# A quantized feed-forward stage that loads its own rows and multiplies in bfloat16 parts

## The edit

`load_pass` and the last `store_pass` are gone, with the SBUF tensor of all rows; the pass reads `after_cross` and writes `out` itself, in groups and half groups. The int8 weights are cast to bfloat16, in which they are exact. Each float32 operand `x` and `hidden` is split into three bfloat16 parts, and each product becomes three, accumulated in PSUM: ScalarE copies the first and second part, VectorE (for `x`) or GpSimd (for `hidden`) makes the first rest, and GpSimd the third part. The down products of group g - 1 run between the units of group g, one row after every second unit, and the norm runs in halves of two rows.

```diff
-            x_tokens = Memory(nc, inner, "layer1").sbuf("x_tokens", [SEQ, BATCH, DIM])
-            load_pass(nc, "reload", x_tokens, after_cross)
-            quantized_ffn_pass(nc, x_tokens, ident, minus_half, ap["L1_ffn_w_gate"], ...
-            store_pass(nc, "result", x_tokens, out)
+        quantized_ffn_pass(nc, after_cross, out, ident, minus_half, ap["L1_ffn_w_gate"], ...
...
+        def unit_back(g, u, p, back):
+            if u >= back:
+                return g, u - back, p
+            if number(g) and g == 0:
+                return None
+            return g - 1, FT + u - back, 1 - p
...
             @block.sync
+                def step(g, p, j):
+                    if not number(g) or g + 2 < GROUPS:
+                        load_rows(g + 2, p)
+                    if not number(g) or g >= 2:
+                        store(g - 2, 1)
+                    if not number(g) or g >= 1:
+                        store(g - 1, 0)
+                    if not number(g) or g + 1 < GROUPS:
+                        load_residual(g + 1, 1 - p)
...
             @block.gpsimd
+                def x_low(g, p):
+                    pool.wait_ge(x_second, g + 1)
+                    nc.gpsimd.tensor_tensor(out=x_parts[p][:, 2, :, :], in0=x_rest[:, :, :], in1=x_parts[p][:, 1, :, :],
+                                            op=ALU.subtract).then_inc(x_third, 1)
+                def hidden_less(g, u, p):
+                    pool.wait_ge(hidden_first, FT * g + u + 1)
...
+                    nc.gpsimd.tensor_tensor(out=hidden_rest[:, u % SLOTS, :], in0=hidden[:, u % SLOTS, :],
+                                            in1=hidden_parts[p][:, 0, u, :], op=ALU.subtract).then_inc(hidden_rest_ready, 1)
+                def hidden_low(g, u, p):
+                    pool.wait_ge(hidden_second, FT * g + u + 1)
+                    nc.gpsimd.tensor_tensor(out=hidden_parts[p][:, 2, u, :], in0=hidden_rest[:, u % SLOTS, :],
+                                            in1=hidden_parts[p][:, 1, u, :], op=ALU.subtract).then_inc(hidden_third, 1)
...
+                def step(g, p, j):
+                    for u in range(FT):
+                        one, two = unit_back(g, u, p, 1), unit_back(g, u, p, 2)
+                        if one:
+                            hidden_less(*one)
+                        if two:
+                            hidden_low(*two)
+                        if u == 1 and (not number(g) or g >= 2):
+                            power(g - 2, 1)
+                        if u == 5 and (not number(g) or g >= 1):
+                            power(g - 1, 0)
+                        if u == 6 and (not number(g) or g < LAST_GROUP):
+                            x_low(g + 1, 1 - p)
...
             @block.scalar
+                def step(g, p, j):
                     for u in range(FT):
                         gate_tanh(g, u)
+                        one, two = unit_back(g, u, p, 1), unit_back(g, u, p, 2)
+                        if one:
+                            hidden_high(*one)
+                        if two:
+                            hidden_middle(*two)
+                        if not number(g) or g < LAST_GROUP:
+                            if u == 3:
+                                x_high(g + 1, 1 - p)
+                            if u == 5:
+                                x_middle(g + 1, 1 - p)
...
             @block.tensor
+                def gate_up(g, u, p):
+                    if u == 0:
+                        pe.wait_ge(x_third, g + 1)
+                    if not number(g) or g >= 1 or u >= 2:
                         pe.wait_ge(hidden_ready, FT * g + u - 1)
+                    for w, ps in ((gate_w, gate_ps), (up_w, up_ps)):
                         for k in range(KD):
+                            for n in range(N_X):
+                                last = nc.tensor.matmul(ps[:, u % 2, 0:TOK], w[:, k, u * 128:(u + 1) * 128],
+                                                        x_parts[p][:, n, k, :], start=(k == 0 and n == 0),
+                                                        stop=(k == KD - 1 and n == N_X - 1))
...
+                def down(g, r, p):
+                    if r == 0:
+                        pe.wait_ge(hidden_third, FT * (g + 1))
+                    if r % HALF == 0:
+                        after(pe, summed, 2 * g - 1 + r // HALF if not number(g) or g >= 1 else 0)
                     for u in range(FT):
+                        for n in range(N_X):
+                            last = nc.tensor.matmul(out_ps[0:SEQ, r // HALF, (r % HALF) * DIM:(r % HALF + 1) * DIM],
+                                                    hidden_parts[p][:, n, u, r * SEQ:(r + 1) * SEQ], down_w[:, u, :],
+                                                    start=(u == 0 and n == 0), stop=(u == FT - 1 and n == N_X - 1))
...
+                def step(g, p, j):
+                    for u in range(FT):
+                        gate_up(g, u, p)
+                        if u == 2 and (not number(g) or g < LAST_GROUP):
+                            turn_x(g + 1, 1 - p, j + p)
+                        if u % 2 and (not number(g) or g >= 1):
+                            down(g - 1, u // 2, 1 - p)
+                turn_x(0, 0, 0)
+                pe.wait_ge(weights_ready, 2)
+                pe.wait_ge(down_ready, 1)
+                group_range(pe, step)
+                for r in range(GROUP):
+                    down(LAST_GROUP, r, LAST_GROUP % 2)
...
             @block.vector
+                def step(g, p, j):
+                    chain.begin(links_before(g))
+                    for u in range(FT):
+                        hide(g, u)
+                        if not number(g) or g >= 2:
+                            if u == 0:
+                                moments(g - 2, 1, p, j - 1)
+                            if u == 2:
+                                scale_rows(g - 2, 1)
+                        if not number(g) or g >= 1:
+                            if u == 4:
+                                moments(g - 1, 0, 1 - p, j - 1 + p)
+                            if u == 6:
+                                scale_rows(g - 1, 0)
+                        if u == 4 and (not number(g) or g < LAST_GROUP):
+                            x_less(g + 1, 1 - p)
```

More of the change, by code:

```diff
@@ L681, in _ @@
                 dve.wait_ge(x_new, BATCH)
[L684 to L695, removed]
 def store_pass(nc, prefix, x_tokens, out):
@@ L1058, in quantized_ffn_pass @@
         down_scale = mem.sbuf("down_scale", [SEQ, DIM])
-        x_rows = mem.sbuf("x_rows", [SEQ, GROUP, DIM])
-        x_t = mem.sbuf("x_t", [128, KD, TOK])
+        x_rows = [mem.sbuf(f"x_rows{p}", [SEQ, GROUP, DIM]) for p in range(2)]
+        x_res = [mem.sbuf(f"x_res{p}", [SEQ, GROUP, DIM]) for p in range(2)]
+        x_parts = [mem.sbuf(f"x_parts{p}", [128, N_X, KD, TOK], BF16) for p in range(2)]
+        x_rest = mem.sbuf("x_rest", [128, KD, TOK])
         tanh_g = mem.sbuf("tanh_g", [128, 2, TOK])
         gated = mem.sbuf("gated", [128, 2, TOK])
[L1063 to L1068, removed]
+        hidden = mem.sbuf("hidden", [128, SLOTS, TOK])
+        hidden_rest = mem.sbuf("hidden_rest", [128, SLOTS, TOK])
+        hidden_parts = [mem.sbuf(f"hidden_parts{p}", [128, N_X, FT, TOK], BF16) for p in range(2)]
+        total = [mem.sbuf(f"total{h}", [SEQ, HALF, DIM]) for h in range(2)]
+        result = [mem.sbuf(f"result{h}", [SEQ, HALF, DIM]) for h in range(2)]
+        stats = mem.sbuf("stats", [SEQ, HALF, 6])
+        mean_var = mem.sbuf("mean_var", [SEQ, HALF, 2])
+        var_eps = mem.sbuf("var_eps", [SEQ, HALF])
+        rstd = mem.sbuf("rstd", [SEQ, HALF])
         gate_ps = mem.psum("gate_ps", [128, 2, BANK])
@@ L1073, in quantized_ffn_pass, with number, group_range @@
         xt_ps = mem.psum("xt_ps", [128, KD, BANK])
-        weights_in, weights_ready, scales_ready = mem.sem("weights_in"), mem.sem("weights_ready"), mem.sem("scales_ready")
+        gate_in, up_in, down_in, scales_in = mem.sem("gate_in"), mem.sem("up_in"), mem.sem("down_in"), mem.sem("scales_in")
+        rows_in = [mem.sem(f"rows_in{p}") for p in range(2)]
+        res_in = [mem.sem(f"res_in{p}") for p in range(2)]
+        stored = [mem.sem(f"stored{h}") for h in range(2)]
+        weights_ready, down_ready, scales_ready = mem.sem("weights_ready"), mem.sem("down_ready"), mem.sem("scales_ready")
         dve_chain_sem = mem.sem("dve_order")
-        rows_ready, xt_done, xt_ready = mem.sem("rows_ready"), mem.sem("xt_done"), mem.sem("xt_ready")
+        xt_done, x_first, x_rest_ready = mem.sem("xt_done"), mem.sem("x_first"), mem.sem("x_rest_ready")
+        x_second, x_third = mem.sem("x_second"), mem.sem("x_third")
         gate_up_done, tanh_ready, hidden_ready = mem.sem("gate_up_done"), mem.sem("tanh_ready"), mem.sem("hidden_ready")
+        hidden_first, hidden_rest_ready = mem.sem("hidden_first"), mem.sem("hidden_rest_ready")
```

(182 more changed lines are left out.)

71 lines of the change are left out of this document (39 added, 32 removed).

## The program it belongs to

```python
def _qmatmul(x, w_int8, scale):
    y = jnp.einsum('bsh,ho->bso', x, w_int8.astype(x.dtype))
    return y * scale
gate = jax.nn.silu(_qmatmul(x, w_gate, s_gate))     # 256 -> 1024
up = _qmatmul(x, w_up, s_up)                        # 256 -> 1024
fuse = gate * up
return _qmatmul(fuse, w_down, s_down)               # 1024 -> 256
...
x = _layernorm(x + _L1_ffn_ref(x, L1_ffn_w_gate, ...), axis=-1)
```

## Where the time went without the edit

| what | us |
|---|---|
| time before, median of 3 runs (3688.02 to 3696.42) | 3691.74 |
| the profiled execution, its own time | 3688.82 |
| its span | 3687.1 |
| TensorE busy in the span (88%) | 3229.7 |
| VectorE busy (63%) | 2324.7 |
| ScalarE busy (45%) | 1644.4 |
| GpSimd busy (31%) | 1156.4 |
| from the issue of the reload (3293.94) to the end of the span | 393.2 |

### Its profile

How to read it: one execution, slowest core, us unless ns; L and a number is a source line. 1 busy time by engine, 2 the same in 40 slices (tenths; PEclk the granted TensorE clock), 3 DMA queues, 4 the chain that set the end, 5 groups by cost and what they waited for, 6 DMA issues and landing times. The chain is left out here.

```text
span 3687.1 us, 103085 instructions
## 1 busy us (share of the span) xinstructions
PE 3229.7 (88%) x36960; PEld 2252.7 (61%) x36960; DVE 2324.7 (63%) x4102; ACT 1644.4 (45%) x3210; POOL 1156.4 (31%) x1864
## 2 busy tenths in 40 slices
PE   5999699989859988897999589999999999968896
PEld 4777455555535555554777357777777777745554
DVE  3665588888835445543455278888888888843442
ACT  2554555555401101011444257777777777741110
POOL 1222466676700000000111234545445444420000
PEclk9999799999979999998999789999999999988998
DMA  1000677777620000000000367787877878730001
GB/s 50 1 0 1 146 195 195 196 195 191 161 88 1 0 0 0 0 0 14 2 0 0 80 145 178 176 181 171 180 175 176 180 171 181 175 98 3 0 0 36
DMA packets 193535, 344.79 MB, mean 94 GB/s; under 512 B 35580, under 2 KB 148880, under 8 KB 185744
## 3 DMA queue, kind: packets, MB, share of 16 engines
q1 hardware_dynamic: 193436, 343.47, 38.9%
HBM read 261.41 MB, written 81.79 MB: 93 GB/s over the span
## 5 line engine op out<-in xcount | busy, mean ns | idle before, releaser
L2303 DVE TENSOR_REDUCE cross_part_max<-cross_max_ps 100x2 f32<-100x960 f32 (+1 forms) x768 | 867.3, 1156 | 198.9 <-PE cross_max_ps L2201 94.5
L2114 ACT ACTIVATE cross_probs<-cross_prob_ps 124x400 f32<-124x400 f32 x1536 | 735.1, 503 | 255.1 <-PE cross_prob_ps L2220 227.4
L2220 PE MATMUL cross_prob_ps<-cross_query_op,cross_key_op 99*128 99x100 bf16 x6144 | 545.7, 209 | 6.8 <-ACT cross_probs L2114 1.6
L2220 PEld LDWEIGHTS cross_prob_ps<-cross_query_op,cross_key_op 99*128 99x128 bf16 x6144 | 376.0, 97 | 219.5 <-ACT cross_probs L2114 105.5
L2201 PE MATMUL cross_max_ps<-cross_key_op,cross_query_op 96*100 96x480 bf16 (+1 forms) x1536 | 462.5, 373 | 2.2 <-DVE cross_part_max L2303 2.2
L2236 PE MATMUL cross_out_ps<-cross_probs,cross_values 120*32 120x100 f32 x12288 | 345.1, 253 | 19.2 <-ACT cross_out_t L2121 16.1
L2236 PEld LDWEIGHTS cross_out_ps<-cross_probs,cross_values 120*32 120x32 f32 x12288 | 260.7, 110 | 52.3 <-issue 22.5
L821 ACT ACTIVATE moe_tanh_g<-moe_gate_ps 128x400 f32<-128x400 f32 x128 | 64.3, 502 | 495.2 <-PE moe_up_ps L852 495.2
L591 DVE TENSOR_REDUCE attn_row_max<-attn_score_ps 100x8 f32<-100x800 f32 x128 | 127.1, 993 | 216.2 <-PE attn_score_ps L426 216.2
L865 PE MATMUL moe_out_ps<-moe_wd,moe_hidden_t 128*100 128x256 f32 x1024 | 232.5, 380 | 14.2 <-DVE moe_total L986 14.2
L852 PE MATMUL moe_gate_ps<-moe_x_t,moe_wg 128*128 128x400 f32 x512 | 206.3, 527 | 43.1 <-DVE moe_hidden_t L975 43.1
(11 more groups left out here) (247 smaller groups left out, 5857.2 us busy)
## 6 DMA issues: line engine op xcount, KB each, us to landing
key_parts<-memory_parts SPq DMA_DIRECT2D x576, 122.0 KB, 2.8
cross_key_op<-key_parts SPq DMA_DIRECT2D x384, 183.0 KB, 2.8
cross_key_op<-key_parts SPq DMA_DIRECT2D x384, 122.0 KB, 2.8
memory_keys<-in_ctx SPq DMA_DIRECT2D x32, 1320.0 KB
cross_keys<-in_ctx SPq DMA_DIRECT2D x32, 1320.0 KB
cross_key_op<-key_parts SPq DMA_DIRECT2D x384, 61.0 KB, 2.8
memory_keys<-in_ctx SPq DMA_DIRECT2D x32, 124.0 KB
cross_keys<-in_ctx SPq DMA_DIRECT2D x32, 124.0 KB
```

The lines of the kernel that those rows point to most:

```text
L2114: nc.scalar.activation(probs[:, (CHUNKS * g + c) % 2, i, :], prob_ps[0:LAST, i % 2, 0:FOUR_Q], ACT.Exp, scale=SCALE).then_inc(probs_ready, 1)
L2220: last = nc.tensor.matmul(target, key_op[g][:, c, i, n * TILE:n * TILE + FULL], query_op[:, FOUR * g + i, :], start=(t < TILES - 1), stop= ...
L2303: nc.vector.tensor_reduce(part_max[:, h:h + 2, c], max_ps[0:SEQ, 2 * pair:2 * pair + 2, 0:chunk_width(c)], AX.X, ALU.max).then_inc(max_tak ...
```

## Expected

The prediction took TensorE to bound every group of the last stage. Head (minus 21 us), first product to last (331 to about 264) and tail (28 to about 9) together gave minus 108 us: 3584 us, range 3566 to 3608.

## Measured

Change in run time: -2.8%.

The changed kernel takes 3588.89 us (median of four runs, 3586.25 to 3590.64) against 3689.88 us for the kernel before (four runs of the same study): a ratio of 0.9723, with a 95% interval of 0.9706 to 0.9740. The profiled execution took 3587.28 us, with a span of 3585.4 us. TensorE is as busy a share of the span as before (88%), GpSimd goes from 31% to 36%, ScalarE from 45% to 48%.

A forecast was written before the change was run, and what follows sets the result against it.

The forecast's parts named there:

- The head: From the stage's reload to its first product: 33.9 us fall to about 13, since rows and weights now load together.
- the tail: End of the stage, after the last product: 28 us fall to about 9, since only half a group is left to store.
- A steady group: Middle of the last stage: a group, repeating each 40.84 us before, was estimated at 33 us; six of them counted.
- The product in three parts: TensorE's products in the last stage: three bfloat16 parts at 0.43 ns per column cost 1.29 ns, against 1.72 in float32.
- the first down product waits: In each group, TensorE's first down product waits about 3.5 us for the third part of the last hidden tile.
- GpSimd's subtraction of 400 columns: GpSimd in each group: about 1.0 us for each of 16 subtractions, not binding by its sum.
- The 1 us of wait for the third part of x: At a group's start: the next group's first product waits some 1 us for the third part of x.
- transposes: TensorE in each group: about 1.3 us of transposes, beside 27.1 us of products.
- the last group: End of the stretch from first product to last: the last group takes about 46 us.
- The first group: Start of the stretch from first product to last: 20 us for the group without down products.
- the stretch from first to last product: Last stage between its two ends: 331 us become about 264, from 20, six of 33 and about 46.
- The one way to a slower kernel: GpSimd's subtractions beside VectorE take about 2.5 times the row, a group costs 47 us: about 3705 us; slower 0.02.

## Afterwards

### Why the prediction was right

The prediction gave 3584 us, with 3566 to 3608 us as its range; 3588.89 us were measured. The touched stage became 102.0 us shorter, for two reasons. The main cause is the shorter product time of TensorE, which sets the pace of the stage: between its first and its last product it was busy for 299.3 us before and is for 236.0 now, while its waits there stayed as they were (32.2 and 33.6 us), so that this stretch became 61.9 us shorter. In a kernel of the new order with float32 products TensorE was busy there for 289.5 us, so 53.5 of the 63.3 us of product time come from the three parts. The other cause is that the passes which reloaded and stored all rows are gone from the two ends of the stage, 40.1 us. The prediction had both, and about these sizes (67 and 40 us; its terms add up to 107 us, where it says 108).

- The head, the time from the stage's first transfer to its first product, was forecast to fall from 33.9 to about 13 us and fell to 13.6; the tail, behind the last product, was forecast to fall from 28 to about 9 us and fell to 8.0. A kernel with the reload and the store put back around the pass got 39.2 us of it back at the two ends. Both passes stood between barriers with no other work beside them.
- A steady group was forecast at 33 us and takes 32.98 (mean of six). Its terms were right in part. The product in three parts costs what was forecast: a row of 24 products of 256 columns takes 2.62 us from its start to the next product's, 0.43 ns a column, and the first down product waits 3.0 to 3.6 us for the third part of the last hidden tile, where 3.5 were forecast. GpSimd's subtraction of 400 columns takes 0.96 to 0.99 us in the mean, where 1.0 was forecast. The 1 us of wait for the third part of x is not there in a steady group; TensorE waits 0.67 us for a hidden tile instead.
- The term that was left out is the clock. Behind four of the seven waits for the third part, and behind the eighth ahead of the last down products, the granted clock fell to 0.50: rows of 2.82 us took 4.24 to 4.49 us, and the last 96 products 13.53 us, where they took 10.68 us when the wait ahead of them was cut from 3.57 to 2.67 us. That is 9.3 us. Of these, 6.4 lie in the six steady groups, where transposes of 0.7 us in a group (1.3 were reckoned) and the missing wait for x made up for them: that these groups came out to the forecast is in part luck. The other 2.9 lie in the last group, which took 48.9 us where 46 were forecast. With 21 of a row's 24 products moved ahead of the wait, the waits fell by 16.4 us, no row of the seven was slow any more, and the kernel took 3562.75 us.
- The first group was forecast at 20 us and took 22.8: its first products run at a granted clock of 0.50 (2.15 to 2.20 us for six of them, against 1.18 later), and 2.6 us pass in a wait for the third part of the second group's x. The first and the last group together are the 5.6 us by which the stretch from first to last product, at 269.6 us, exceeds the forecast of 264.
- What the prediction did not see is how the two parts of the change act on each other. It let a group fall from 40.84 us by its products alone, from 36 us to 28.4, with waits about as long as before. In sum this came out. But the waits before and after are not the same ones. In a kernel of the new order with float32 products TensorE is busy almost without a gap from its first gate product to its last down product, at the full clock after the first 15 us, and a group takes 36.02 us, where it took 40.84 when gate products waited for the norm and down products for the last hidden tile. So the new order alone removes the old waits, and earns 42.0 of the 61.9 us. The three parts then take another 8.6 us of products out of a group (8 units of 2.69 us and 4 rows of 3.45 us in float32, of 2.03 and 2.62 us in parts), 69 us in eight groups, and give 49 of them back as new waits for the split and as half-rate products. How much the three parts would have saved in the old order was not run, so the 61.9 us cannot be divided between the two once and for all. The Trainium skill's page "FP8 and Floating Point Precision", section "TensorE Precision Notes", says that a true float32 product takes four passes through the array; the traces agree, with 1.68 ns a column in float32 and 0.42 in one bfloat16 part.
- The one way to a slower kernel that the prediction named, GpSimd's subtractions at 2.5 times their length when they run beside VectorE, did not come: they kept their 1 us. But TensorE sets the pace with little to spare. A kernel that left out a third of all products, some 71 us by their columns, became only 32 us faster: 22.3 us went into longer waits, 16.9 of them for VectorE's hidden tiles and 5.4 for GpSimd's third parts, and some 17 us into products at the lower clock.

### What to carry to other kernels

When a change both reorders the work and makes the bound engine's operations cheaper, follow that engine's busy time and its waits apart, and run the new order at the old cost once: here it showed that the order could remove every wait between the products, and that the split of the operands put as many back. A wait of TensorE is priced with what its clock loses behind it, and it can sometimes be split, as here, so that all products whose inputs are ready run ahead of it. A pass of pure transfers between barriers was worth its full length here, once its rows could travel with the groups that use them.

### What the runs showed of the hardware

- A wait of much the same length did or did not cost the clock. In the changed kernel, rows behind 3.57, 3.40, 3.56 and 3.25 us of idle time took 4.24 to 4.49 us, rows behind 3.03, 3.41 and 3.25 us took 2.82; behind 1.0 to 1.3 us, in the kernel with the wait split, none was slow. Why one wait of 3.25 us cost the clock and another did not, the runs do not show.
- GpSimd's subtractions of 400 columns took 0.96 to 0.99 us in the mean beside VectorE, the 1.0 us reckoned from an earlier stage, but some of VectorE's operations grew. Changed kernel (busy us, mean ns, idle before):

```profile
L1332 DVE SCALAR_TENSOR_TENSOR qffn_hidden<-qffn_gated,qffn_product_scale,qffn_up_ps 128x400 f32<-128x400 f32 x64 | 40.4, 631 | 3.4
...
L1359 DVE TENSOR_SCALAR qffn_result<-qffn_total,qffn_mean_var,qffn_rstd 100x256 f32<-100x256 f32 x32 | 20.1, 668 | 2.4 <-POOL qffn_rstd L1177 2.4
L1344 DVE TENSOR_TENSOR qffn_total<-qffn_total,qffn_x_res 100x512 f32<-100x512 f32 x16 | 14.8, 927 | 0.9
...
L1353 DVE TENSOR_SCALAR qffn_var_eps<-qffn_mean_var 100x2 f32<-100x2 f32 x16 | 8.1, 504 | 0.5
```

The same operations in the float32 kernel of the new order, where GpSimd has no subtractions:

```profile
L1249 DVE SCALAR_TENSOR_TENSOR qffn_hidden<-qffn_gated,qffn_product_scale,qffn_up_ps 128x400 f32<-128x400 f32 x64 | 40.4, 631 | 2.7
...
L1276 DVE TENSOR_SCALAR qffn_result<-qffn_total,qffn_mean_var,qffn_rstd 100x256 f32<-100x256 f32 x32 | 11.7, 407 | 2.4 <-POOL qffn_rstd L1143 2.4
L1261 DVE TENSOR_TENSOR qffn_total<-qffn_total,qffn_x_res 100x512 f32<-100x512 f32 x16 | 11.1, 692 | 0.9
...
L1270 DVE TENSOR_SCALAR qffn_var_eps<-qffn_mean_var 100x2 f32<-100x2 f32 x16 | 2.7, 168 | 0.6
```

The scaling grew from 407 to 668 ns, the addition of two SBUF tensors from 692 to 927, and the addition of a constant to two numbers from 168 to 504, while the hidden tile's operation, with one operand in PSUM, kept its 631 ns. The Trainium skill's page "SBUF — State Buffer", section "Who interferes with whom", says that VectorE and GpSimd share one pair of SBUF ports, that whoever starts first holds it for its whole instruction, and that VectorE contends for it when an instruction reads two SBUF inputs or runs in a mode that uses both ports. The additions of two SBUF tensors agree with it (927 against 692 ns), and so does the tile with a PSUM operand (631 in both); the runs do not show which mode the scaling and the addition of a constant ran in, so for these two the cause stays open.
